# Perceiver layer with ternary FFN: where the tail waits for rounded weights, how its last pair is ordered, and how its last FFN is split over tiles and engines

### Which function is being tuned?

```python
x = x + xattn(layernorm(x), ctx, Wq, Wk, Wv, Wo, bo)      # 16 x 64 rows against 16 x 1601
x = x + attn(layernorm(x), Wq, bq, Wk, bk, Wv, bv, Wo, bo)
x = x + ffn(layernorm(x), w_gate, w_up, w_down)

def act_quant(x):                                          # by rows
    scale = 127 / clip(max(abs(x)), 1e-5);  return clip(round(x * scale), -128, 127) / scale
def weight_quant(w):                                       # one scale for the matrix
    scale = 1 / clip(mean(abs(w)), 1e-5);   return clip(round(w * scale), -1, 1) / scale
def bitlinear(x, w): return act_quant(x) @ weight_quant(w).T
def ffn(x):
    return bitlinear(square(relu(bitlinear(x, w_gate))) * bitlinear(x, w_up), w_down)
```

### Which lines change?

Five things, all in the tail:

- The wait for the three rounded weights moves from the head of step (1, 0) on TensorE to the products that read them. `weights_q` is parted into `round_w` and `limit_w`; `limit_w(1)` and both for weight 2 move into step (1, 0) of VectorE, behind the scales of the FFN input. The wait `heads_ok` moves to `turn_xq` of pair 0.
- In steps (1, 0) and (2, 1) tile 0 of `cross_out` stands in front of `turn_o`, and its sum and statistics in front of VectorE's `split_o`; `hidden_scales` stands in front of `take_outputs`, and ScalarE's `round_hidden` in front of its `split_o`.
- In step (3, 2) TensorE does `attention_out` in front of `turn_hq`, and VectorE does `add_ffn(2)` only in the last step, behind `take_xq`.
- In step (none, 3) `turn_xq` and the gate product use `a_ps`, so that the up product waits for `add_ffn(2)` and not for the gate to be read. ScalarE takes relu and square tile by tile, VectorE `hidden` too; ScalarE rounds and takes tile 0 of the hidden rows, VectorE tile 1. `hid` and `xqT` change places in memory.
- The loop over steps (1, 0) and (2, 1) is unrolled on ScalarE, VectorE and TensorE.

```diff
@@ ScalarE
-            def round_hidden(p):
+            def round_hidden(p, ts=(0, 1)):
                 act.wait_ge(T["hscale"], p + 1)
-                for t in range(2):
+                for t in ts:
...
-                if pf is not None:
+                if pf is not None and pa is not None:
                     take_gate(pf)
                     square_gate(pf)
+                if pa is None:
+                    for t in range(2):
+                        take_gate(pf, (t,), a_all)
+                        square_gate(pf, (t,))
                 if pa is not None:
                     exp_turn(pa)
                 if pf is None:
                     round_weights(2)
+                if pf is not None:
+                    round_hidden(pf, (0, 1) if pa is not None else (0,))
                 if pa is not None:
                     split_o(pa)
                 if pf is not None:
-                    round_hidden(pf)
-                    take_hq(pf)
+                    take_hq(pf, (0, 1) if pa is not None else (0,))
@@ VectorE
-            def weights_q(n):
+            def round_w(n):
 
                 dve.wait_ge(wround_ok, n + 1)
                 dve.tensor_scalar(w_q8[n], w_raw[n].rearrange("p (n c) -> p n c", n=NJ), ROUND - 1.0, ROUND, ALU.max, ALU.subtract).then_inc(wclip_ok, 1)
+
+            def limit_w(n):
+
                 dve.wait_ge(wclip_ok, n + 1)
                 dve.tensor_scalar(w_q8[n], w_q8[n], 1.0, None, ALU.min).then_inc(wq8_ok, 1)
...
+            def round_hidden(t):
+
+                dve.wait_ge(T["hscale"], RT // 2)
+                dve.tensor_scalar(hid[:, t, :], hid[:, t, :], hscale[:, t:t + 1], ROUND, ALU.mult, ALU.add
+                                  ).then_inc(T["hround_v"], 1)
+
+            def take_hq(t):
+
+                dve.wait_ge(T["ht"], RT - 1 + t)
+                dve.tensor_scalar(hqT[:, t, :].rearrange("p (o n) -> p o n", o=2), f_all[:, 2 * t:2 * t + 2, :],
+                                  ROUND, None, ALU.subtract).then_inc(T["ht_out_v"], 1)
...
-                if pf is not None:
-                    take_xq(pf)
+                    take_xq(pf, f_ps if pa is not None else a_ps)
+                    if pa is None:
+                        add_ffn(pf - 1)
                     scale_of_hidden(pf)
+                    if starts(pf):
+                        limit_w(1)
+                        dve.wait_ge(T["heads_lo"], 2)
+                        round_w(2)
+                        limit_w(2)
...
                 if pf is not None:
-                    hidden(pf)
+                    if pa is not None:
+                        hidden(pf)
+                    else:
+                        for t in range(2):
+                            hidden(pf, (t,))
+                    hidden_scales(pf)
                 if pa is not None:
                     take_outputs(pa)
-                if pf is None:
-                    weights_q(1)
-                if pf is not None:
-                    hidden_scales(pf)
-                if pa is not None:
+                    if ahead:
+                        add_cross(pa + 1, a_ps, (0,))
+                        statistics(0, "1", pa + 1, x_a, (0,))
+                    if pf is None:
+                        round_w(1)
                     split_o(pa)
-                if pf is not None:
-                    if pa is not None and not is_last(pa):
-                        add_cross(pa + 1)
-                        statistics(0, "1", pa + 1, x_a)
-                        normalise_rows(0, "1", pa + 1, x_a, xn_a)
+                if ahead:
+                    add_cross(pa + 1, a_ps, (1,))
+                    statistics(0, "1", pa + 1, x_a, (1,))
+                    normalise_rows(0, "1", pa + 1, x_a, xn_a)
...
                     statistics(1, "2", pa, x_f)
-                    if pf is None:
-                        dve.wait_ge(T["heads_lo"], 2)
-                        weights_q(2)
...
-                if pf is not None:
+                if pa is None:
+                    round_hidden(1)
+                    take_hq(1)
+                if pf is not None and not is_last(pa):
                     add_ffn(pf)
@@ TensorE
-            def inner(p, m, name, ts=(0, 1)):
-
-                for t in ts:
+            def inner(p, m, name, banks=f_ps):
+
+                pe.wait_ge(wq8_ok, m + 1)
+                for t in range(2):
                     if m == 0:
                         pe.wait_ge(T["xqt_out"], p * 2 + (t + 1))
+                    elif is_last(p):
+                        pe.wait_ge(T["x3"], p * 2)
                     else:
                         pe.wait_ge(T["relu"], p * 2 + (t + 1))
...
+                ahead = pa is not None and pf is not None and not is_last(pa)
                 if pa is not None:
                     turn_soft(pa, (0, 1))
-                if pa is not None:
                     values(pa)
+                    if ahead:
+                        cross_out(pa + 1, a_ps, (0,))
                     turn_o(pa)
                     if pf is None:
                         turn_x(pa + 1)
-                    elif not is_last(pa):
-                        cross_out(pa + 1)
-                if pf is not None:
+                    if ahead:
+                        cross_out(pa + 1, a_ps, (1,))
+                if pf is not None and ahead:
                     turn_hq(pf)
                 if pa is not None:
                     attention_out(pa)
-                    if pf is not None and not is_last(pa):
-                        turn_x(pa + 1)
+                if pf is not None and not ahead:
+                    turn_hq(pf)
+                if ahead:
+                    turn_x(pa + 1)
                 if pf is not None:
                     ffn_out(pf)
 
             step(0, None)
-            pe.wait_ge(wq8_ok, 3)
-            pe.wait_ge(heads_ok, PAIRS * 4)
-            with pe.Fori(0, RT // 2 - 2) as i:
-                step(i + 1, i)
-            step(RT // 2 - 1, RT // 2 - 2)
+            for p in range(RT // 2 - 1):
+                step(p + 1, p)
             step(None, RT // 2 - 1)
```

More of the change, by code:

```diff
@@ L155, in perceiver_layer @@
         assert at + 2 * AH * S <= NT * NQ
-        xn_f, relu, hid = in_prob(0, 0, D), in_prob(0, 2 * D, F), in_prob(0, 2 * D + 2 * F, F)
-        xqT = in_prob(0, 2 * D + 4 * F, D // 2).bitcast(BF16)
+        xn_f, relu, hid = in_prob(0, 0, D), in_prob(0, 2 * D, F), in_prob(0, 3 * D + 2 * F, F)
+        xqT = in_prob(0, 2 * D + 2 * F, D // 2).bitcast(BF16)
         assert 3 * D + 4 * F <= 3 * KD * F
@@ L251, in perceiver_layer @@
             "xround", "xqt", "xqt_out", "gate", "up", "relu", "relu2", "hid", "hmax", "a2", "c", "hraw", "habs",
-            "hinv", "hscale", "out_k", "hround", "ht", "ht_out", "y3", "x3")}
+            "hinv", "hscale", "out_k", "hround", "hround_v", "ht", "ht_out", "ht_out_v", "y3", "x3")}
         ld_sq = [sem(f"ld_sq{n}") for n in range(3)]
@@ L781, in take_v, with take_gate, square_gate @@
                                 ACT.Copy).then_inc(T["v_sb"], 1)
-            def take_gate(p):
-                for t in range(2):
+            def take_gate(p, ts=(0, 1), banks=f_all):
+                for t in ts:
                     act.wait_ge(T["gate"], p * 2 + (t + 1))
-                    act.activation(relu[:, t, :].rearrange("p (o n) -> p o n", o=2), f_all[:, 2 * t:2 * t + 2, :], ACT.Relu
+                    act.activation(relu[:, t, :].rearrange("p (o n) -> p o n", o=2), banks[:, 2 * t:2 * t + 2, :], ACT.Relu
                                    ).then_inc(T["relu"], 1)
-            def square_gate(p):
-                for t in range(2):
+            def square_gate(p, ts=(0, 1)):
+                for t in ts:
                     act.wait_ge(T["relu"], p * 2 + (t + 1))
@@ L814, in split_o, with take_hq @@
                                    bias=bias_qkv[:, 2, k:k + 1], scale=1.0).then_inc(T["ot_hi"], 1)
-            def take_hq(p):
-                for t in range(2):
+            def take_hq(p, ts=(0, 1)):
+                for t in ts:
                     act.wait_ge(T["ht"], p * 2 + (t + 1))
@@ L845, in step @@
                 if pf is not None:
-                    round_hidden(pf)
-                    take_hq(pf)
+                    take_hq(pf, (0, 1) if pa is not None else (0,))
             step(0, None)
-            with act.Fori(0, RT // 2 - 2) as i:
-                step(i + 1, i)
-            step(RT // 2 - 1, RT // 2 - 2)
+            for p in range(RT // 2 - 1):
+                step(p + 1, p)
             step(None, RT // 2 - 1)
@@ L948, in key_masks, with statistics @@
                                       ).then_inc(biask_ok, 1)
-            def statistics(n, stage, p, x):
-                for t in range(2):
+            def statistics(n, stage, p, x, ts=(0, 1)):
+                for t in ts:
                     dve.wait_ge(T["x" + stage], p * 2 + (t + 1))
```

(58 more changed lines are left out.)

### What does the profiler show before the change?

The page is one execution under the profiler, slowest core; times in us unless marked ns, Lnnn a source line. Parts: engine busy times, 40 slices in busy tenths (PEclk is TensorE's granted clock), DMA queues, the critical chain, the costliest instruction groups (busy, mean ns, idle before and its releaser), DMA issues.

```text
span 864.7 us, 14319 instructions
## 1 busy us (share of the span) xinstructions
PE 797.0 (92%) x4427; PEld 636.4 (74%) x4434; DVE 609.4 (70%) x1021; ACT 592.2 (68%) x967; POOL 549.9 (64%) x385
## 2 busy tenths in 40 slices
PE   5799999999999999999999999999999778688965
PEld 2667787878787778778787878787888567576753
DVE  5336676867677767777777767686869896577663
ACT  3357777777777868678777777777777747456643
POOL 3186968777786879687867887787777861202100
PEclk9699999999999999999999999999999998899987
DMA  7121413232322223132314131323224300000000
GB/s 247 54 76 53 125 53 101 59 98 58 95 76 76 76 76 99 52 102 74 110 41 124 52 100 52 103 61 91 65 87 148 100 6 2 1 1 12 13 14 12
DMA packets 51230, 61.51 MB, mean 71 GB/s; under 512 B 6896, under 2 KB 37888, under 8 KB 51200
## 3 DMA queue, kind: packets, MB, share of 16 engines
q1 hardware_dynamic: 51200, 61.13, 23.7%
HBM read 60.07 MB, written 1.05 MB: 71 GB/s over the span
## 4 chain that ended last, share of the span: by engine, by line
PE 78%; DVE 9%; issue 6%; ACT 3%; POOL 3%; DMA 0%; DVEq 0%; POOLq 0%; ACTq 0%
PE low L1278 31%; PE high L1308 27%; PE low L1265 2%; PE high L1329 2%; PE low L1340 2%; PE high L1426 2%; PE low L1469 2%; POOL pt_lo L467 2%; PE low L1541 2%; PE low L1294 1%; DVE nmax_a L1098 1%; PE high L1563 1%; PE high L1318 1%; DVE qp_lo L912 1%; PE high L1498 1%
## 5 line engine op out<-in xcount | busy, mean ns | idle before, releaser
L467 POOL TENSOR_TENSOR pt_lo<-prob,pt_hi 128x512 fp32r<-128x512 f32 (+1 forms) x208 | 271.2, 1305 | 136.1 <-ACT pt_hi L613 135.4
L601 ACT ACTIVATE prob<-low 128x512 f32<-128x512 f32 x192 | 114.5, 596 | 130.7 <-PE low L1278 130.0
L866 DVE TENSOR_TENSOR top<-low,top 128x512 f32<-128x512 f32 (+1 forms) x176 | 121.1, 688 | 113.7 <-ACT prob L601 111.8
L1308 PE MATMUL high<-pt_hi,cn_hi 128*128 128x512 f32 (+1 forms) x416 | 167.4, 402 | 4.0 <-POOL pt_lo L467 4.0
L1308 PE MATMUL high<-pt_hi,cn_lo 128*128 128x512 f32 (+1 forms) x416 | 163.9, 394 | 0.0
L1308 PE MATMUL high<-pt_lo,cn_hi 128*128 128x512 f32 (+1 forms) x416 | 163.6, 393 | 0.0
L879 DVE TENSOR_TENSOR prob<-prob,low 128x512 f32<-128x512 f32 (+1 forms) x208 | 140.8, 677 | 1.6 <-PE low L1294 1.5
L606 ACT ACTIVATE prob<-prob 128x512 f32<-128x512 f32 (+1 forms) x208 | 129.9, 625 | 15.7 <-DVE prob L879 15.5
L613 ACT ACTIVATE pt_hi<-prob 128x512 fp32r<-128x512 f32 (+1 forms) x208 | 131.6, 633 | 12.4 <-PE high L1308 3.6
L1278 PE MATMUL low<-qp_hi,ct_hi 128*128 128x512 f32 (+1 forms) x416 | 133.6, 402 | 6.5 <-DVE qp_lo L912 5.4
L461 POOL TENSOR_TENSOR cn_lo<-raw_n,cn_hi 128x1024 fp32r<-128x1024 f32 x64 | 127.6, 1993 | 8.4 <-ACT cn_hi L595 7.3
(11 more groups left out here) (189 smaller groups left out, 1070.3 us busy)
## 6 DMA issues: line engine op xcount, KB each, us to landing
raw_t<-in_ctx_t SPq DMA_DIRECT2D x48, 512.0 KB, 3.6
raw_n<-in_ctx_nat SPq DMA_DIRECT2D x48, 512.0 KB, 3.8
raw_t<-in_ctx_t SPq DMA_DIRECT2D x16, 65.0 KB, 2.0
raw_n<-in_ctx_nat SPq DMA_DIRECT2D x16, 65.0 KB
xs<-in_x SPq DMA_DIRECT2D x2, 512.0 KB, 3.8
prob<-in_w_gate SPq DMA_DIRECT2D x1, 1024.0 KB, 8.2
prob<-in_w_up SPq DMA_DIRECT2D x1, 1024.0 KB, 4.7
prob<-in_w_down SPq DMA_DIRECT2D x1, 1024.0 KB, 5.4
```

The source lines that it names most:

```text
L467: pool.tensor_tensor(pt_lo[0:n, at, :], prob[0:n, par, t, :], pt_hi[0:n, at, :].bitcast(F32), ALU.subtract).then_inc(pt_lo_ok, 1)
L601: act.activation(prob[0:n, par, u, :], from_[0:n, :], ACT.Copy).then_inc(raw_ok, 1)
L866: dve.tensor_tensor(top[0:n, :], from_[0:n, :], prob[0:n, par, 0, :] if u == 1 else top[0:n, :], ALU.max).then_inc(bank_free, 1)
L1308: last = pe.matmul(acc_ps[2 * par + k][:, :], c_n[0:n, t, k * P:(k + 1) * P], p_t[0:n, h, :], start=(t == 0 and i == 0), stop=(t == NT - 1 ...
```

### What were the times without the change?

| | before |
|---|---|
| median of 3 runs | 872.68 us (864.46 to 873.08) |
| profiled execution, own time | 866.48 us |
| profiled execution, span | 864.7 us |
| TensorE (PE) busy | 797.0 us, 92% of the span |
| VectorE (DVE) busy | 609.4 us, 70% |
| ScalarE (ACT) busy | 592.2 us, 68% |
| mean granted TensorE clock | 0.966 of full speed |
| the tail | from about 714 us to the end |

### What happened to the run time?

Faster: a run takes 0.6% less time than it did.

| | before | after |
|---|---|---|
| median of 20 runs | 872.15 us (864.46 to 882.27) | 865.39 us (861.35 to 869.73) |
| ratio, 95% interval | | 0.994, 0.9914 to 0.9966 |
| profiled execution, own time / span | 866.48 / 864.7 us | 869.27 / 867.5 us |
| mean granted TensorE clock of it | 0.966 | 0.956 |

The account below looks back on a forecast made before the run. It took the last 150 us to be bound by a chain from TensorE to VectorE or ScalarE and back, no engine full. Terms of 6, 1, 3.3 and 1 us sum to 11.3 us: 861.4 us, between 852 and 867.

Parts of the forecast that it names:

- the moved rounding: First boundary: rounding moved into step (1, 0), 2.6 us, was to fit into VectorE's wait for the scores.
- half of the cross output: Steps (1, 0) and (2, 1): half of 2.87 us of cross output was to move into a wait of 0.8 us.
- First boundary: Output projection to projections of step (1, 0): no wait for VectorE's rounding of the third weight; 6 us in all.
- The 1.5 us for the projections behind it: Projections of step (1, 0): slow after idle time, 5.46 against 3.10 us; 1.5 us of those 2.4 counted as gain.
- Limiting the second weight: First boundary: the limit of the second weight leaves the path, 0.7 us.
- Steps (1, 0) and (2, 1): Cross output partly moved into a wait, with scales now ahead of the outputs: 0.5 us a step, 1 us.
- Step (3, 2): Attention output no longer waits for a 1.04 us rounding and 3.48 us transposes; after losses, 3.3 us gained.
- Last FFN: Last FFN: tile 0 is squared without waiting for the relu of tile 1; 1 us.
- Rounding on two engines: Last FFN: claimed to gain nothing, as TensorE never waited for the second tile's rounding.
- Unrolling: Loop over steps (1, 0) and (2, 1): should cost nothing, the first turn taking as long as the second.
- The way to slower, a falling clock in the middle steps: Three middle steps: new idle places lower TensorE's clock, adding 8 to 10 us each, to 887 us; slower given 0.04.

### Why the prediction named the right side and twice the gain

The forecast added up four terms, 6, 1, 3.3 and 1 us, to 11.3 us. The change gained 0.6% by the ratio, about 5 us, and 6.8 us by the medians.

The main cause of the measured gain is the first boundary: TensorE no longer stands 3.8 us idle until VectorE has rounded the third FFN weight, and the products behind that wait no longer run at half clock. To separate the parts, both kernels were also run with repeated products in TensorE's waits, which raised the median of the mean granted clock from 0.962 to 0.985 in the changed kernel; there the whole change gained 5.3 us by the medians of the times (6.1 by the medians of the spans, from the first to the last instruction). With the wait for the rounded weights and their rounding alone put back in that changed kernel, the time rose by 3.6 us by the medians, 4.4 by the spans, and 4.4 by the lengths of the steps in the traces.

What failed is the sum, not the side. Most of the missing gain lies in three steps of the reasoning: that the moved rounding would fit into a wait at its old length, that transposes read at half clock would give back their half-clock time, and that half of the cross output would move into a wait of TensorE. The kernels with one part put back ran on another chip than the one that they are compared with, so each difference of medians is uncertain by 1 to 2 us; lengths inside the traces do not depend on that, and are given first.

- **First boundary, forecast 6 us, measured 4.4 (3.6 by medians).** The wait of 3.8 us left the path as said. The 1.5 us for the projections behind it were real too: they took 5.46, 5.46 and 4.62 us in the three traces that keep the wait, and 2.84 us without it in the changed kernel. Together, from the start of the output projection to the first FFN input, 12.89 us became 7.95, a gain of 4.9 where 5.3 were counted. Two things went wrong. Limiting the second weight, counted at 0.7 us, brought 0.15 (from the start of the transposes ahead of the output projection to its own start, 2.65 us became 2.50), because VectorE then waits 0.49 us for ScalarE. And the moved rounding was said to fit into VectorE's wait for the scores at its old 1.2 us; it took 3.3 us beside a GpSimd operation, and step (1, 0) was 0.7 us longer for it.
- **Steps (1, 0) and (2, 1), forecast 1 us, measured nothing.** Half of the cross output was to move into TensorE's idle 0.8 us ahead of it, less a little because on VectorE the scales of the hidden rows now stand ahead of the attention outputs. This is the step of the reasoning that failed outright. With TensorE at full clock, VectorE sets the end there: the first half of the cross output has to wait until VectorE has taken the first tile's attention outputs, behind 0.9 us of scales, and TensorE's wait shrank only from 0.81 to 0.68 us. With the order of these two steps put back the time was 0.1 us lower by spans and 0.9 by medians. In the one profile of the changed kernel without repeated products, where the values product took 5.77 us, the cross output did start right behind it, so this holds for full clock only.
- **Step (3, 2), forecast 3.3 us, measured 1.8 in the step.** The mechanism was right. The size came from transposes of 3.48 us, a half-clock reading; with TensorE kept busy they take 1.9 to 2.1 us. The forecast also missed an effect of the same order on the last FFN: TensorE now works until shortly before the last gate products, and these run at full clock. With the order of step (3, 2) alone put back, eight gate products took 3.57 us instead of 1.89 and the last FFN 17.4 us instead of 15.5. The medians show 1.8 us for both together, the spans 2.5.
- **Last FFN, forecast 1 us.** Its stretch is 1.2 us shorter in the plain traces and 1.3 us in those with TensorE kept busy, so the number came out, but partly by luck. In both pairs of traces 0.8 us are the first gate products, at full clock after the change. Squaring tile 0 ahead of the relu of tile 1 brought 0.8 to 0.9 us from the first relu to VectorE's first product, and going tile by tile on VectorE cost 0.3 of it. This part was not put back by itself. Rounding on two engines gained nothing, as said.
- **Unrolling.** It cost nothing that can be seen: with the order of before, step (2, 1) took 30.09 us unrolled and 30.13 in the loop, TensorE kept busy in both.
- **The way to slower, a falling clock in the middle steps.** It was priced at 8 to 10 us a step (its own figures, 14 us at 5.46 for 3.10, give 10.7). The clock did fall in the profile of the changed kernel, at 4.7 and 3.8 us in steps (1, 0) and (2, 1). But over the single runs the changed kernel does not have the lower clock: the mean granted clock has a median of 0.962 in its 20 runs and of 0.963 in 17 runs of the kernel before. Keeping TensorE busy took 12.9 us from the kernel before and 10.2 us from the changed one, 1.5% and 1.2%, so the clock does not explain the missing half. A single profile shows chiefly where the half clock happened to fall. This is why the profiled execution of the changed kernel is 2.8 us longer than that of before while its median is 6.8 us lower.

What stays open: whether the change moves the half clock from the first boundary into the middle steps. With only the waits on the weights moved, step (1, 0) in its old order took 35.95 us in the one profile, like the 35.39 us of the whole change, so the new order is not needed for it; the moved waits are in both. The kernel before, kept busy, was not at full clock everywhere either (0.93 in the last FFN), so the 5.3 us still hold some of the clock.

### What carries over to other kernels?

Before a duration from a trace goes into a sum, look at the granted clock of its stretch: a product read at half clock takes less once TensorE is kept busy (here transposes of 3.48 us took 1.9 to 2.1), and moving it then brings less. In this kernel TensorE waited twice in each middle step; repeating products whose results were already right in these waits was worth 10 us, more than the reordering of five places. When an operation is moved in front of another on an engine, ask whether that engine sets the end once the faster one is at full clock, and what the moved operation will run beside.

### What did the runs show of the hardware?

The granted clock of TensorE, in the stretch from taking the scores to about the end of the cross output of step (1, 0): the kernel before, the changed kernel, and the changed kernel with TensorE's waits filled by repeated products. The columns are the stretch, its length, busy times by engine with instruction counts, the granted clock, DMA share and GB/s.

```profile
757.43:772.00 14.57, 11.17 (x111) 9.46 (x111) 12.60 (x20) 7.66 (x10) 0.20 (x1) 0.88 0.01 1
```

```profile
752.62:768.00 15.38, 11.40 (x92) 10.07 (x91) 11.47 (x18) 6.24 (x6) 0.00 (x0) 0.66 0.00 1
```

```profile
753.30:767.00 13.70, 11.62 (x119) 8.99 (x118) 12.10 (x20) 6.74 (x8) 0.00 (x0) 1.00 0.01 1
```

In all three TensorE waits for ScalarE's exponentials ahead of two groups of transposes. It was idle there for 1.99 and 0.55 us in the kernel before, for 2.66 and 1.32 us in the changed one, and the clock fell; with the waits filled 0.93 and 0.47 us were left, and it did not. In the changed kernel it then stayed at half through the values product although TensorE was busy with it all the time (5.8 us instead of 3.3). The Trainium skill, "TensorE: Matmul & The Clock Gate", section "HAM oscillation — how this bites in real kernels", describes a kernel whose bursts of products are short against its waits, so that the clock falls at every one; the traces agree, with 0.88 and 0.66 over the stretches with the waits and 1.00 with the waits filled.

VectorE and GpSimd hold each other up. In the timeline of the changed kernel GpSimd splits the heads while VectorE rounds weight 2:

```profile
748.37 2.52 POOL L566 TENSOR_TENSOR cn_lo<-heads,cn_hi 128x1024 fp32r<-128x1024 f32 x1 [2.79 <-ACT cn_hi L638]
...
748.59 3.38 DVE L1095 TENSOR_SCALAR heads<-prob 128x2048 bf16<-128x2048 f32 x1
```

The same rounding of another weight of this size takes 1.22 us when GpSimd is idle; here it ends 1.1 us after GpSimd's operation, about as if it had begun when that ended. In the kernel kept busy with the order of step (3, 2) put back, the rounding happened to start first, and the next VectorE operation, the limit, waited instead:

```profile
747.43 1.22 DVE L1097 TENSOR_SCALAR heads<-prob 128x2048 bf16<-128x2048 f32 x1
...
747.80 3.08 POOL L566 TENSOR_TENSOR cn_lo<-heads,cn_hi 128x1024 fp32r<-128x1024 f32 x1 [3.38 <-ACT cn_hi L638]
...
748.68 2.74 DVE L1102 TENSOR_SCALAR heads<-heads 128x2048 bf16<-128x2048 bf16 x1
```

The limit takes 0.69 us undisturbed, and GpSimd's operation 2.37 us in the kernel before, against 2.74 and 3.08 us here. The Trainium skill, "SBUF — State Buffer", section "SBUF: two separate sides", says that the port pair which the two engines share is held by one of them for a whole instruction while the other blocks; both traces agree.
